# Second and third layer normalised in pieces of four, two and two tiles, and one sum of rows moved behind the first masked maximum

## What was changed

The norms of the second and third layer run in three pieces of four, two and two tiles instead of two halves. The moments of the middle piece stand right behind the shift of the first one, ahead of the last residuals. TensorE's `turn` waits for two tiles at a time. One sum of gathered rows (`run_sum`) moves behind the first masked maximum of the second attention. The norms of the first layer and of the next graph keep their halves.

```diff
+        HALVES = (range(0, HALF), range(HALF, T))
+        PIECES = [HALVES, (range(0, 4), range(4, 6), range(6, T)), (range(0, 4), range(4, 6), range(6, T))]
+        def piece_no(b, layer, f):
+            return 8 * b + (0, 2, 5)[layer] + f + 1
...
 # ScalarE, layer 1
                 layer_deviation(b, 1, 1)
                 turn(b, 1, 0)
                 layer_norm(b, 1, 1)
+                layer_deviation(b, 1, 2)
+                layer_norm(b, 1, 2)
                 turn(b, 1, 1)
...
 # ScalarE, layer 2
                     if t == 6:
                         layer_deviation(b, 2, 0)
                     if t == T:
+                        layer_deviation(b, 2, 1)
                         layer_norm(b, 2, 0)
-                layer_deviation(b, 2, 1)
                 turn(b, 2, 0)
                 layer_norm(b, 2, 1)
+                layer_deviation(b, 2, 2)
+                layer_norm(b, 2, 2)
                 turn(b, 2, 1)
...
 # TensorE
             def turn(b, layer, f):
-                pe.wait_ge(h_ready, b * 3 * T + T * layer + HALF * (f + 1))
                 if layer == 0 and f:
                     pe.wait_ge(h_t_ready, b * 6 + 1)
                 o = turn_banks[layer][f]
                 for t in range(HALF):
+                    if t in (0, 2):
+                        pe.wait_ge(h_ready, b * 3 * T + T * layer + HALF * f + t + 2)
                     last = pe.transpose(o[:, rows(t)], h[:, HALF * f + t, :], ident[:, :])
                 last.then_inc(h_turned, 1)
...
 # VectorE
             def layer_moments(b, layer, f):
-                dve.wait_ge(x3_ready if layer == 2 else x2_ready, b * T + HALF * f + HALF)
-                moments_of(xres, st, mv, f, v_att, ch, moments)
+                dve.wait_ge(x3_ready if layer == 2 else x2_ready, b * T + PIECES[layer][f].stop)
+                moments_of(xres, st, mv, PIECES[layer][f], v_att, ch, moments)
...
                     if t == 5:
                         layer_shift(b, 1, 0)
-                layer_moments(b, 1, 1)
+                        layer_moments(b, 1, 1)
+                layer_moments(b, 1, 2)
                 layer_shift(b, 1, 1)
+                layer_shift(b, 1, 2)
                 run_second(3)
...
-                run_sum()
                 for t in range(T + 2):
                     if t < T:
                         masked_max(b, t)
+                    if t == 0:
+                        run_sum()
                     if t == 1 and has_next:
                         choose(b + 1, 1 - parity, nxt)
...
                     if t == 7:
                         layer_shift(b, 2, 0)
-                layer_moments(b, 2, 1)
+                        layer_moments(b, 2, 1)
+                layer_moments(b, 2, 2)
                 layer_shift(b, 2, 1)
+                layer_shift(b, 2, 2)
                 run_first(2)
```

More of the change, by code:

```diff
@@ L554, in _, with deviation @@
             act.preload_act_table_set("natural_log_exp_and_others")
-            def deviation(mv_, rstd_, f, at, mom, rr):
-                half = slice(HALF * f, HALF * f + HALF)
-                act.wait_ge(mom, at + f + 1)
+            def deviation(mv_, rstd_, tiles, count, mom, rr):
+                half = slice(tiles.start, tiles.stop)
+                act.wait_ge(mom, count)
                 act.activation(rstd_[:, half], mv_[:, half, 1], ACT.Ln, bias=eps_sb[:, 0:1])\
@@ L563, in deviation, with normalise @@
                 act.activation(rstd_[:, half], rstd_[:, half], ACT.Exp, scale=-0.5).then_inc(rr, 1)
[L565 to L569, removed]
+            def normalise(src, dst, rstd_, shift_, tiles, count, rr, sr, ready):
+                act.wait_ge(rr, count)
+                act.wait_ge(sr, count)
+                for t in tiles:
                     act.activation(dst[:, t, :], src[:, t, :], ACT.Relu, bias=shift_[:, t:t + 1],
@@ L573, in next_deviation @@
             def next_deviation(nb, f):
-                deviation(n_mv, n_rstd, f, nb * 2, n_moments, n_rstd_ready)
+                deviation(n_mv, n_rstd, HALVES[f], nb * 2 + f + 1, n_moments, n_rstd_ready)
             def next_norm(nb, f, first):
@@ L579, in next_norm @@
                     act.wait_ge(table_stored, nb * 16)
-                normalise(xin, h0, n_rstd, n_shift, f, nb * 2, n_rstd_ready, n_shift_ready, h0_ready)
+                normalise(xin, h0, n_rstd, n_shift, HALVES[f], nb * 2 + f + 1, n_rstd_ready, n_shift_ready, h0_ready)
             def next_turn_features(nb, banks):
@@ L599, in layer_deviation @@
             def layer_deviation(b, layer, f):
-                deviation(mv, rstd, f, b * 6 + 2 * layer, moments, rstd_ready)
+                deviation(mv, rstd, PIECES[layer][f], piece_no(b, layer, f), moments, rstd_ready)
             def layer_norm(b, layer, f):
-                normalise(xres if layer else x1, h, rstd, shift, f, b * 6 + 2 * layer, rstd_ready, shift_ready,
-                          h_ready)
+                normalise(xres if layer else x1, h, rstd, shift, PIECES[layer][f], piece_no(b, layer, f), rstd_ready,
+                          shift_ready, h_ready)
             def turn(b, layer, f):
@@ L1204, in _, with moments_of @@
         def _(dve):
-            def moments_of(src, st_, mv_, f, own_sem, own, mom):
-                tiles = range(HALF * f, HALF * f + HALF)
+            def moments_of(src, st_, mv_, tiles, own_sem, own, mom):
                 for t in tiles:
@@ L1213, in moments_of, with shift_of @@
                 last.then_inc(mom, 1)
-            def shift_of(mv_, rstd_, shift_, f, at, rr, sr):
-                half = slice(HALF * f, HALF * f + HALF)
-                dve.wait_ge(rr, at + f + 1)
+            def shift_of(mv_, rstd_, shift_, tiles, count, rr, sr):
+                half = slice(tiles.start, tiles.stop)
+                dve.wait_ge(rr, count)
                 dve.scalar_tensor_tensor(out=shift_[:, half], in0=mv_[:, half, 0], scalar=-1.0, in1=rstd_[:, half],
@@ L1221, in layer_moments @@
             def layer_moments(b, layer, f):
-                dve.wait_ge(x3_ready if layer == 2 else x2_ready, b * T + HALF * f + HALF)
-                moments_of(xres, st, mv, f, v_att, ch, moments)
+                dve.wait_ge(x3_ready if layer == 2 else x2_ready, b * T + PIECES[layer][f].stop)
+                moments_of(xres, st, mv, PIECES[layer][f], v_att, ch, moments)
             def layer_shift(b, layer, f):
-                shift_of(mv, rstd, shift, f, b * 6 + 2 * layer, rstd_ready, shift_ready)
+                shift_of(mv, rstd, shift, PIECES[layer][f], piece_no(b, layer, f), rstd_ready, shift_ready)
             def score_of(parity, t):
@@ L1585, in next_moments @@
                 dve.wait_ge(x_loaded, nb * 16 + 16)
-                moments_of(xin, n_st, n_mv, f, v_next, own, n_moments)
+                moments_of(xin, n_st, n_mv, HALVES[f], v_next, own, n_moments)
             def next_shift(nb, f):
-                shift_of(n_mv, n_rstd, n_shift, f, nb * 2, n_rstd_ready, n_shift_ready)
+                shift_of(n_mv, n_rstd, n_shift, HALVES[f], nb * 2 + f + 1, n_rstd_ready, n_shift_ready)
             def first_moments(b, f, own):
                 dve.wait_ge(x1_ready, b * 2 + f + 1)
-                moments_of(x1, st, mv, f, v_next, own, moments)
+                moments_of(x1, st, mv, HALVES[f], v_next, own, moments)
             def attention(b, parity, has_next, has_far):
```

## The computation

```python
h = jnp.maximum(_layernorm(x), 0.0); x = x + _L0_gnn_ref(adj, h, ...)   # maximum over up to 25 neighbours, then linear
h = jnp.maximum(_layernorm(x), 0.0); x = x + _L1_gnn_ref(h, adj, ...)   # attention, additive scores
h = jnp.maximum(_layernorm(x), 0.0); x = x + _L2_gnn_ref(h, adj, ...)   # attention, scores q k^T
h = jnp.maximum(_layernorm(x), 0.0); x = x + _L3_gnn_ref(h, adj, ...)   # attention, 8 heads, additive scores

def _layernorm(x, axis=-1, eps=1e-05):
    m = jnp.mean(x, axis=axis, keepdims=True)
    v = jnp.var(x, axis=axis, keepdims=True)
    return (x - m) / jnp.sqrt(v + eps)
```

## The kernel as it stood

| | |
|---|---|
| time, median of 3 (lowest to highest) | 1720.44 us (1720.27 to 1720.47) |
| profiled execution: its time / its span | 1720.83 us / 1719.1 us |
| busy, share of the span: TensorE, VectorE, ScalarE, GpSimd | 84%, 80%, 69%, 56% |
| chain that ended last: TensorE, VectorE, ScalarE, issue | 42%, 32%, 16%, 6% |

### Profiler output for the unedited kernel

How to read it: one execution, slowest core, us unless ns; L and a number is a source line. 1 busy time by engine, 2 the same in 40 slices (tenths; PEclk the granted TensorE clock), 3 DMA queues, 4 the chain that set the end, 5 groups by cost and what they waited for, 6 DMA issues and landing times.

```text
span 1719.1 us, 35732 instructions
## 1 busy us (share of the span) xinstructions
PE 1450.1 (84%) x13909; PEld 1062.7 (62%) x13909; DVE 1382.0 (80%) x4059; ACT 1191.7 (69%) x1611; POOL 961.9 (56%) x922
## 2 busy tenths in 40 slices
PE   4986887989798887989879896989879897889976
PEld 3444665766476765766657764767657665658655
DVE  6865878988798887988799987988789875984478
ACT  5403478956698487975698577984789556983686
POOL 3777675665755577555766757555766657300000
PEclk8998998989989998989989899989989899999998
DMA  6442344132611326122521325113431124000000
GB/s 225 118 56 50 105 86 80 41 93 52 126 36 41 99 47 124 39 63 73 102 63 35 102 51 125 38 38 98 75 80 42 44 50 52 22 14 1 1 1 14
DMA packets 72634, 111.83 MB, mean 65 GB/s; under 512 B 16099, under 2 KB 50022, under 8 KB 72422
## 3 DMA queue, kind: packets, MB, share of 16 engines
q0 software_dynamic: 28416, 58.25, 19.5%
q1 hardware_dynamic: 44006, 50.95, 9.2%
HBM read 100.75 MB, written 8.39 MB: 63 GB/s over the span
## 4 chain that ended last, share of the span: by engine, by line
PE 42%; DVE 32%; ACT 16%; issue 6%; POOL 2%; DMA 0%; POOLq 0%; DVEq 0%; another core or an unknown queue 0%; ACTq 0%
PE ps_a L1106 7%; DVE pos L1480 6%; PE ps_m L1067 5%; PE ps_e L1040 4%; ACT pos L643 4%; ACT vp_sb L629 4%; PE ps_m L1094 4%; PE ps_a L994 3%; PE ps_e L914 3%; DVE best_in L1244 3%; PE ps_a L1059 3%; DVE v_sb L1555 3%; DVE gathered L1347 3%; ACT h L570 3%; DVE vp_sb L1464 2%
## 5 line engine op out<-in xcount | busy, mean ns | idle before, releaser
L468 POOL DMA_INDIRECT gathered<-feature_table,idx x792 | 834.1, 1053 | 416.4 <-issue 242.1
L643 ACT ACTIVATE pos<-ps_e,big_dst 128x1024 bf16<-128x1024 f32 x544 | 557.6, 1184 | 30.8 <-DVE pos L1488 15.5
L1480 DVE TENSOR_TENSOR pos<-pos,mask_t 128x1024 bf16<-128x1024 bf16 x504 | 318.1, 687 | 0.2 <-ACT pos L643 0.2
L1106 PEld LDWEIGHTS ps_a<-vp_sb,pos 128*128 128x128 bf16 x4096 | 214.7, 104 | 33.8 <-DVE pos L1480 20.2
L1106 PE MATMUL ps_a<-vp_sb,pos 128*128 128x102 bf16 x4096 | 229.5, 220 | 0.7 <-DVE pos L1476 0.7
L462 POOL TENSOR_TENSOR all_out<-all_out,recip 128x1024 f32<-128x1024 f32 (+1 forms) x8 | 15.0, 1871 | 306.7 <-DVE recip L1574 306.7
L914 PE MATMUL ps_e<-h_t,src_bc 128*128 128x512 f32 x288 | 139.3, 606 | 0.0
L1526 DVE CUSTOM_DVE_ANT_0 pos<-ps_e,pos 128x1024 f32<-128x1024 f32 x64 | 78.1, 1221 | 75.7 <-ACT pos L712 64.0
L1067 PE MATMUL ps_m<-pos 128*128 128x128 f32 x1024 | 125.4, 276 | 8.5 <-DVE xres L1538 8.5
L1040 PE MATMUL ps_e<-h_t,v_sb 128*128 128x512 f32 x256 | 131.9, 597 | 0.0
L994 PE MATMUL ps_a<-vp_sb,pos 128*128 128x129 bf16 x1536 | 110.2, 231 | 24.0 <-DVE vp_sb L1464 19.9
(11 more groups left out here) (237 smaller groups left out, 2611.1 us busy)
## 6 DMA issues: line engine op xcount, KB each, us to landing
adj_sb<-in_adj SPq DMA_DIRECT2D x30, 1024.0 KB, 17.2
gathered<-feature_table,idx POOLq DMA_INDIRECT x792
xin<-in_x SPq DMA_DIRECT2D x8, 512.0 KB, 9.3
x<-in_x SPq DMA_DIRECT2D x8, 512.0 KB, 4.0
feature_table<-h SPq DMA_DIRECT2D x8, 512.0 KB, 5.4
out_x<-xres SPq DMA_DIRECT2D x7, 512.0 KB
pos<-in_adj SPq DMA_DIRECT2D x2, 1024.0 KB, 11.3
over_rows<-feature_table,over_idx POOLq DMA_INDIRECT x96, 5.3
```

Of the source, the lines that this page charges most:

```text
L468: pool.indirect_dma_start(out=out, out_offset=None, in_=tables[parity], in_offset=bass.IndirectOffsetOnAxis(ap=index, axis=0)).then_inc(do ...
L643: act.activation(pos[:, head % 2, j, :], wide_e[head % 2 if g else 1], ACT.Relu, bias=big_dst[:, j, head:head + 1], scale=STEEP).then_inc( ...
L1106: last = pe.matmul(tiles_a[:, t, 0:6 * W], pos[:, head % 2, j, rows(t)], vp[1][:, j, head, :, :].rearrange("p k w -> p (k w)"), start=Fals ...
L1480: dve.tensor_tensor(here, here, mask_t[:, j, :], ALU.min).then_inc(pos_ready, 1)
```

## Measured

Change in run time: -0.23%.

| | before | after |
|---|---|---|
| time, median (lowest to highest), 20 runs each, side by side | 1721.14 us (1720.14 to 1722.92) | 1717.11 us (1714.51 to 1720.17) |
| profiled execution: its time / its span | 1720.83 / 1719.1 us | 1720.17 / 1718.4 us |
| busy share of the span: TensorE, VectorE, ScalarE, GpSimd | 84%, 80%, 69%, 56% | 84%, 80%, 70%, 57% |

The ratio is 0.9977 (0.9971 to 0.9983): 0.23% faster, 4 us. The changed kernel's times scatter over 5.7 us, and the profiled execution is its slowest one. So its span is only 0.66 us shorter than that of the kernel before, and the cause has to be read from the stages.

What follows compares the result with a forecast made beforehand. The prediction took a chain hopping between TensorE, VectorE and ScalarE as the bound. About 0.5 us per batch in the third layer, 4 us over eight, and about nothing elsewhere gave 1716.9 us, range 1712.0 to 1720.8.

Steps and rivals of the forecast that it cites:

- The forecast's own sum of 4 us: Third layer's tails: about 0.5 us saved per batch, 4 us over eight; second layer and moved sum together about no change.
- the third layer's tail: After the third layer's last residual: 3.6 instead of 3.9 us, and two transposes less give another 0.25; about 0.5 per batch.
- Almost no cost: Third layer: VectorE waits for TensorE before the last residual, so moments of tiles 4 and 5 fit in earlier almost free.
- The second layer: Norm ends about 0.4 us later, transposes give 0.25 back: 0.1 slower in seven batches; with the last, about no change.
- The step on the last graph's second layer: Second layer's tail in the last batch, which has no search to fill VectorE: some 0.5 us faster.
- The step on the moved sum: Sum of rows behind the first masked maximum: the later shift delays the search about 1.2 us; with the move, nothing gained or lost.

## Looking back

### Why the prediction was right in the time and partly wrong in the steps

The forecast of 1716.9 us met 1717.11 by luck, since two errors cancel in it. The stages that the change was meant for save 7.3 us (5.72 in the third layer, 0.35 in the second, 1.22 at the moved sum), not 4. And stretches at TensorE's lower clock, which the forecast had put at nothing, take part of it back: 5.1 us in the profiled execution. The forecast's own sum of 4 us would have given 1716.4 from the 1720.44 measured before.

**Main cause: the third layer's tail is 0.71 us shorter in every graph.** Each attention ends in eight residuals, one for each tile. The tail, from the last residual of the second attention to the first projection of the third, fell from 5.30 to 4.59 us in all eight graphs, 5.7 us. With the pieces and the split transposes in the third layer alone, the same 0.71 us came off in every graph, and the kernel took 1718.45 us against 1722.66 (ratio 0.9983, 0.9974 to 0.9993). The mechanism was right: VectorE waits 2.21 us for TensorE ahead of the last residual, so the moments of two tiles fit in earlier. The size was off, 0.5 us forecast. The pieces give 0.5 us of it and not 0.28. The deviation of the middle piece stood long before (in the third graph at 647.41 us, where the last moments end at 653.31), so its shift runs right behind the last moments and its norm starts 0.14 us after them, where 0.35 had been put. The last piece's deviation and shift take 0.80 us, where 0.95 had been put. The two last moments take 0.77 us, more than the 0.64 forecast. The transposes give the other 0.21, forecast as 0.25.

"Almost no cost", as forecast for the moved moments, held too, with one exception. The profiled execution of the changed kernel loses 0.22 us in two graphs at a clock of 1.00. The timeline of VectorE in the fourth graph, in the kernel before and then in the changed one, where the sixth residual ends 0.49 us later:

```profile
845.09 0.16 DVE L1533 RECIPROCAL recip<-row_sum 128x1 f32<-128x1 f32 x1 [0.36 <-PE ps_m L1067]
```

```profile
845.07 0.16 DVE L1229 SCALAR_TENSOR_TENSOR shift<-mv,rstd 128x4 f32<-128x4 f32 x1 [1.77 <-issue]
845.14 0.48 DVE L1220 BATCH_NORM_STATS2 st<-xres 128x6 f32<-128x128 f32 x2
845.66 0.25 DVE L1223 BATCH_NORM_AGGREGATE mv<-st 128x2 f32<-128x6 f32 x2
845.82 0.13 DVE L1544 RECIPROCAL recip<-row_sum 128x1 f32<-128x1 f32 x1
```

The moments stand ahead of the seventh residual, which begins with this reciprocal and waited only 0.36 us before. Where the shift ahead of them comes 3.5 us after the sixth residual, and not 3.2, they hold it up. This is 0.4 to 0.7 us over all graphs in the traces with the third layer's pieces, and nothing in those without them.

**The second layer gave nearly nothing, as forecast.** VectorE is full there until the last residual. The moments put ahead of it delay it by 0.67 us, and the tail behind it is 0.71 shorter; the forecast was 0.1 us slower. Split transposes alone shorten this tail by 0.22 us, so the pieces themselves cost 0.18 here, where about 0.4 had been put.

**The step on the last graph's second layer failed.** It was to win 0.5 us, since no search fills VectorE there. From the last residual to the copy of the query product its tail took 10.90 us in both kernels. The timelines show why, first that of the kernel before, then that of the changed one:

```profile
1576.58 1.64 ACT L570 ACTIVATE h<-xres,shift,rstd 128x128 f32<-128x128 f32 x4
...
1580.20 0.60 PE L909 MATMUL ps_a<-ident,h 128*128 128x128 f32 x4
```

```profile
1575.92 4.48 PE L910 MATMUL ps_e<-before,identh 128*128 128x512 f16 x20
...
1578.19 0.88 ACT L577 ACTIVATE h<-xres,shift,rstd 128x128 f32<-128x128 f32 x2 [0.29 <-DVE shift L1229]
...
1580.24 0.60 PE L921 MATMUL ps_a<-ident,h 128*128 128x128 f32 x4
```

The last norm ends at 1578.22 before and at 1579.07 after, and in both the transposes stand behind twenty filler matmuls (work of TensorE whose result nobody uses) until 1580.2. The forecast had counted filler as work that gives way; TensorE takes it in program order. In the other graphs the same stretch takes 7.32 us before and 6.61 after.

**The step on the moved sum failed for the first graph.** "Nothing is gained" held in seven graphs. In the first one, moments of a later graph stand between the search and the sum. The timeline of the kernel before, first graph, from the copy of the query product:

```profile
202.99 1.11 ACT L698 ACTIVATE v_sb<-ps_e,cols 128x1024 f32<-128x1024 f32 x1 [1.09 <-PE ps_e L914]
...
205.35 0.87 DVE L1209 BATCH_NORM_STATS2 n_st<-xin 128x6 f32<-128x128 f32 x4
...
207.72 2.04 DVE L1347 TENSOR_TENSOR gathered<-gathered 128x768 f32<-128x768 f32 x4
209.80 0.29 DVE L1347 TENSOR_TENSOR agg<-gathered 128x128 f32<-128x128 f32 x1
210.01 1.22 DVE L1526 CUSTOM_DVE_ANT_0 pos<-ps_e,pos 128x1024 f32<-128x1024 f32 x1
```

And in the changed kernel:

```profile
203.61 1.11 ACT L707 ACTIVATE v_sb<-ps_e,cols 128x1024 f32<-128x1024 f32 x1 [1.10 <-PE ps_e L926]
...
209.40 1.19 DVE L1537 CUSTOM_DVE_ANT_0 pos<-ps_e,pos 128x1024 f32<-128x1024 f32 x1
...
210.52 2.08 DVE L1358 TENSOR_TENSOR gathered<-gathered 128x768 f32<-128x768 f32 x4
```

The masked maximum of the kernel before has no idle time ahead of it: VectorE came late, and the sum was on the path. From the query product's copy (202.99 before, 203.61 after) to it, the time fell from 7.02 to 5.79 us, 1.2 us once. With the sum moved alone, the step fell by 1.72 us in the first graph and by nothing in the others. The forecast had taken the rows of a later graph for all eight.

**What it left out: the lower clock takes part of it back.** In the profiled execution of the changed kernel, the step from the sixth to the last residual of the second attention takes 1.7 us longer in three graphs, 5.1 in all, with a mean granted clock of 0.82 in each of the three and 1.00 in the other five. In the slowed stretch of the third graph it averaged 0.57, against 1.00 in the kernel before, behind 4 us in which TensorE was busy for 2.01 in both. In that profile the lower clock swallowed most of what the third layer saved. With eleven filler matmuls in TensorE's two waits there, in graphs one to six, the clock stayed at 1.00 in this step in all graphs, only the 0.68 us that the moved moments cost were left, and the kernel took 1711.97 us, 0.9947 of the kernel before (0.9933 to 0.9960). The same filler in the kernel before gave 1720.50, a ratio that shows no difference (0.9995, 0.9986 to 1.0004). So the change is worth 8.5 us with the filler in both kernels, and 4 us without it. The Trainium skill, page "TensorE: Matmul & The Clock Gate", section "HAM oscillation — how this bites in real kernels", describes how a wait of TensorE between bursts lets the clock fall, so that the next burst starts at half rate. These traces agree in that the clock averaged 0.57 behind two waits and stayed at 1.00 with filler in them. They differ in that the waits, 1.30 and 1.99 us, are shorter than the 3 to 5 us of that section's example, and in that the same waits left the clock at 1.00 in other graphs.

Open: why the clock falls in three graphs of one execution and not in the others, where TensorE has the same waits. It does not hang on the third layer's pieces: with the sum moved alone it fell at this place in one graph, with the split transposes alone in two, with the second layer's pieces and the sum in two. Of the 8.5 us, the stages account for 6.6 (5.72 third layer, 0.35 second, 1.22 sum, less the 0.68 of the moved moments); the rest lies in the stages between the projection and the next graph and ahead of the first, and wasn't followed up. An order with the middle shift ahead of the last moments wasn't tried in either layer; in the third, ScalarE sat idle for 0.84 us until that shift.

### What to carry to other kernels

Split a norm's tail where the engine that feeds it waits anyway; where that engine is full, the piece taken from the end only moves in front of the same end. Read filler and one-off work (first and last round) in their own rounds, since there the path differs. Compare the granted clock stage by stage before a gain is called smaller than the sum of its stages: here each slowed graph hid 1.7 us of it. And look at what a piece of work moved into a wait stands ahead of: here two moments held up the next residual where the wait was short.

### What the runs showed of the hardware that was not expected

The lower clock level came behind a stretch with TensorE half busy (2.01 of 4.00 us) and waits of 1.30 and 1.99 us, and only in some graphs of an execution; in the kernel before it stayed away behind the same stretch. It cost 1.7 us in each of three graphs: in the slowed stretch the same eight transposes took 1.90 us and not 1.09. The timeline of TensorE in the kernel before, third graph, and then in the changed kernel:

```profile
643.99 1.09 PE L1059 MATMUL ps_a<-ident,pos 128*128 128x128 f32 x8 [1.99 <-ACT pos L705]
```

```profile
643.93 1.90 PE L1071 MATMUL ps_a<-ident,pos 128*128 128x128 f32 x8 [1.99 <-ACT pos L714]
...
645.62 2.83 PE L1079 MATMUL ps_m<-pos 128*128 128x128 f32 x16
```

The sixteen products took 2.83 us, before 1.95. Nor was it expected that eleven filler matmuls in each of six graphs would bring the times of the kernel before from within 4.5 us to within 1.3 us of each other.
